# A two-layer decoder kernel: gates, convolution taps and triangular inverses by pairs of sequences instead of by halves of the heads

**Profiler page.** The page is one execution under the profiler, slowest core; times in us unless marked ns, Lnnn a source line. Parts: engine busy times, 40 slices in busy tenths (PEclk is TensorE's granted clock), DMA queues, the critical chain, the costliest instruction groups (busy, mean ns, idle before and its releaser), DMA issues. The chain is left out here.

```text
span 431.0 us, 7181 instructions; the slowest of 8 cores (426.0 to 431.0 us)
## 1 busy us (share of the span) xinstructions
PE 345.4 (80%) x2829; PEld 259.5 (60%) x2829; DVE 298.9 (69%) x668; ACT 193.6 (45%) x393; POOL 109.6 (25%) x96
## 2 busy tenths in 40 slices
PE   0869886989999999923172569995899899989995
PEld 0524764778888534401042569764678787768994
DVE  4497788684876695799999984988013636686653
ACT  0499443477762268613142212323233532449911
POOL 2017176851420119850030002220203501111000
PEclk9995897999999999985595555598599955789998
DMA  6998400000000000001000000000000000000000
GB/s 147 269 266 164 167 3 0 0 2 2 3 2 0 0 0 2 0 0 37 0 2 2 2 0 2 2 0 2 2 2 0 2 2 2 0 2 2 8 1 20
DMA packets 11117, 12.00 MB, mean 28 GB/s; under 512 B 3350, under 2 KB 8774, under 8 KB 11084
## 3 DMA queue, kind: packets, MB, share of 16 engines
q1 hardware_dynamic: 9420, 11.00, 9.7%
q10 hardware_dynamic: 1664, 0.54, 0.5%
HBM read 11.27 MB, written 0.27 MB: 27 GB/s over the span
## 5 line engine op out<-in xcount | busy, mean ns | idle before, releaser
L1073 POOL TENSOR_TENSOR delta_norm<-delta_norm,minus_half 128x8 f32<-128x8 f32 x8 | 13.3, 1665 | 108.1 <-DVE delta_norm L1125 108.1
L196 POOL TENSOR_TENSOR rstd<-spread,minus_half 128x1 f32<-128x1 f32 x24 | 13.7, 572 | 88.0 <-DVE spread L189 88.0
L858 PE MATMUL ps<-delta_wv,delta_xT 128*128 128x512 f32 x64 | 32.1, 648 | 0.2 <-ACT delta_ba L988 0.2
L1098 DVE TENSOR_TENSOR all_lanes<-ps,all_lanes 128x512 f32<-128x512 f32 x32 | 20.1, 692 | 6.5 <-POOL all_lanes L1066 4.3
L1066 POOL TENSOR_TENSOR all_lanes<-all_lanes,delta_beta 128x1024 f32<-128x1024 f32 x8 | 15.2, 1896 | 34.0 <-ACT all_lanes L1008 34.0
L1302 DVE TENSOR_TENSOR delta_x<-delta_x,delta_prod 128x30 f32<-128x30 f32 (+14 forms) x60 | 22.2, 370 | 1.9
L858 PEld LDWEIGHTS ps<-delta_wv,delta_xT 128*128 128x128 f32 x64 | 13.0, 213 | 15.1 <-issue 15.1
L1292 DVE TENSOR_TENSOR delta_prod<-delta_x 128x30 f32<-128x30 f32 (+14 forms) x60 | 19.9, 331 | 1.9
L952 PEld LDWEIGHTS ps<-all_lanes 128*128 128x128 f32 x128 | 19.9, 244 | 1.8 <-issue 0.8
L952 PE MATMUL ps<-all_lanes 128*128 128x64 f32 x128 | 20.7, 330 | 0.1
L1032 ACT ACTIVATE all_lanes<-ps 64x512 f32<-64x512 f32 x16 | 9.5, 592 | 23.8 <-PE ps L944 18.4
(11 more groups left out here) (290 smaller groups left out, 957.0 us busy)
## 6 DMA issues: line engine op xcount, KB each, us to landing
delta_wv<-in_L_attn_conv SPq DMA_DIRECT2D x4, 512.0 KB, 15.1
quant_n<-in_L_ffn_expert_w SPq DMA_DIRECT2D x1, 1024.0 KB, 8.0
early_context_wkv<-in_L_xattn_Wkv SPq DMA_DIRECT2D x1, 512.0 KB, 5.6
routed_w<-in_L_ffn_w1T SPq DMA_DIRECT2D x1, 512.0 KB, 5.1
routed_w<-in_L_ffn_w2T SPq DMA_DIRECT2D x1, 512.0 KB, 5.9
routed_w<-in_L_ffn_w3T SPq DMA_DIRECT2D x1, 512.0 KB, 6.1
early_delta_raw<-in_L_attn_WqkvT SPq DMA_DIRECT2D x2, 256.0 KB, 8.1
delta_wqk<-in_L_attn_WqkvT SPq DMA_DIRECT2D x1, 512.0 KB, 17.4
```

Source lines behind the costliest of these rows:

```text
L858: mm = nc.tensor.matmul(bank(T, b, 0), D_.xT[:, b, k:k + 128], D_.wv[:, k, 512 * h:512 * h + 512], start=(k == 0), stop=(k == 3))
L1098: mm = nc.vector.tensor_tensor(by_key_head(out[h][:, b, :, :])[:, :, r, :, :], product, by_key_head(D_.gd[h][:, b, :, :])[:, :, r, :, :], ...
```

**Timings so far.**

- time, median of 3 (lowest, highest): 432.35 us (431.74, 433.76)
- profiled execution: its time, span of the slowest core: 432.85 us, 431.0 us
- spans of the 8 cores: 426.0 to 431.0 us
- TensorE busy: 345.4 us (80%), 2829 matmuls
- VectorE busy: 298.9 us (69%), 668 instructions
- ScalarE busy: 193.6 us (45%), 393 instructions
- GpSimd busy: 109.6 us (25%), 96 instructions

**Computes.**

```python
x = x + L0_attn(ln(x))                  # attention in a window of 64
x = x + L0_xattn(ln(x), ctx, mask, ...)
x = x + L0_ffn(ln(x))                   # routed experts
x = x + L1_attn(ln(x))                  # the gated delta rule, below
x = x + L1_xattn(ctx, ctx, ln(x))
x = x + L1_ffn(ln(x))                   # quantised experts

def L1_attn(h):
    mixed = silu(depthwise_conv4(h @ W_qkv.T, conv_w))   # causal, 4 taps
    z, beta = h @ W_z.T, sigmoid(h @ W_b.T)
    g = -exp(A_log) * softplus(h @ W_a.T + dt_bias)
    q, k, v = split(mixed)               # q, k repeated for 16 heads, q * 64**-0.5
    def step(S, inp):                    # over the 128 positions
        q_t, k_t, v_t, g_t, b_t = inp
        S = S * exp(g_t)
        delta = (v_t - S^T k_t) * b_t
        S = S + outer(k_t, delta)
        return S, S^T q_t
    o = scan(step, 0, ...)
    h_ = o * silu(z)
    h_ = h_ * rsqrt(mean(h_*h_) + 1e-6) * norm_weight
    return h_ @ W_out.T
```

**Modification.**

- Gates, convolution and inverse chains are run once for sequences 0 and 1 and once for sequences 2 and 3 (`PAIRED`; upper-case letters in `MERGE` are the second pair), all 16 heads at a time. An inverse chain still has 32 systems for each partition and runs twice. The gates have 2 x 24 steps of half the width; each tap and projection becomes two operations of 256 columns.
- ScalarE gathers the diagonal 32x32 tiles of `n` into a compact buffer (`compact`), so that VectorE transposes it in one operation over 128 partitions (`spread`) instead of four over 32; `placed` too is one operation instead of four, and the zeroing of `nb` is gone.
- The 64x64 inverse is kept as two tiles (`turn`, `join`): a solve of 8 matmuls 64x64 becomes 8 of 32x32 and 8 of 64x32. ScalarE copies two bands more for each sequence and half (`settle`).
- The waits that spanned all sequences are narrowed to the pair where buffers allow, weights of the early stages change places, two small loads change queues, and all the step orders are new.

```diff
-        "scalar": "xT ba silu_v.0 silu_z.0 decay.0 decay.1 keep_q.0 join.0 keep_u0.0 keep_u1.0 square.0 keep_hT.0 "
-                  "silu_v.1 silu_z.1 keep_q.1 join.1 keep_u0.1 keep_u1.1 square.1 keep_hT.1",
+        "scalar": "xT ba silu_v.0 silu_z.0 decay.0 compact.0 decay.1 compact.1 settle.0 keep_q.0 join.0 keep_u0.0 keep_u1.0 square.0 keep_hT.0 "
+                  "silu_v.1 silu_z.1 settle.1 keep_q.1 join.1 keep_u0.1 keep_u1.1 square.1 keep_hT.1",
...
+PAIRED = {
+    "gates": {"vector": " ".join(f"gate.{k}" for k in range(GATES)), "scalar": "exps"},
+    "conv": {"tensor": " ".join(f"project.{k}" for k in range(4)),
+             "scalar": "tap3.0 tap3.1 silu.0 silu.1 tap3.2 tap3.3 silu.2 silu.3",
+             "vector": " ".join(f"tap{t}.{k}" for k in range(4) for t in (2, 1, 0))},
+    "inverse": {"vector": "spread diagonal " + " ".join(f"product.{k} update.{k}" for k in COLUMNS) + " turned placed"},
+}
 TOGETHER = {
-    "gates": {"vector": " ".join(f"gate.{k}" for k in range(GATES)), "scalar": "exps"},
-    "conv": {"tensor": "taps_ps " + " ".join(f"project.{c}" for c in range(8)),
-             "scalar": "taps " + " ".join(" ".join(f"tap3.{c}" for c in half) + " " + " ".join(f"silu.{c}" for c in half) for half in (range(4), range(4, 8))),
-             "vector": " ".join(f"tap{k}.{c}" for c in range(8) for k in (2, 1, 0))},
-    "inverse": {"vector": " ".join(f"spread.{h} diagonal.{h} " + " ".join(f"product.{h}.{k} update.{h}.{k}" for k in COLUMNS)
-                                   + f" turned.{h}" + ("" if h else " zeros") + f" placed.{h}" for h in HALVES)},
     "sizes": {"scalar": " ".join(f"size.{k}" for k in range(9))},
     "quant": {"vector": "borders decay.0 decay.1 decay.2 mask_keys scale.0 half.0 cut.0 split.0 split.1 split.2 split.3 decay.3 scale.1 half.1 cut.1",
-              "scalar": "sign.0 decay_exp sign.1 scale_out",
...
-CHUNKS = (0, 1, 4, 5, 2, 3, 6, 7)
+
+CHUNKS = (0, 4, 2, 6)
...
-    D_.nb, D_.xc, D_.qh = late("nb", [128, B * 8, 64]), late("xc", [128, B * 8, 32]), late("qh", [128, B * 8, 32])
+
+
+
+    nb_region = [T.mem.part(T.late_region, 8192 * p, 8192) for p in range(2)]
+    nb = [T.mem.within(nb_region[p], "delta_") for p in range(2)]
+    D_.turn, D_.join = ([nb[p](f"{n}{p}", [128, 32, 32]) for p in range(2)] for n in ("turn", "join"))
+    D_.compact = [T.mem.within(nb_region[p], "delta_")(f"compact{p}", [128, 32, 32]) for p in range(2)]
+    late = T.mem.within(T.mem.part(T.late_region, 16384, 5056), "delta_")
     D_.x, D_.prod = late("x", [128, 32, 32]), late("prod", [128, 240])
...
-                pe.wait_ge(*inverse.done("vector", f"turned.{h}"))
+                pe.wait_ge(*inverse.done("vector", "turned", b // 2))
                 for i in range(8):
                     for g in range(2):
-                        rows, down = slice(64 * g, 64 * g + 32), slice(64 * g + 32, 64 * g + 64)
-                        mm = nc.tensor.matmul(T.ps[b][down, 32 * i:32 * i + 32], D_.n[h][rows, b, i, down], D_.xc[rows, 8 * b + i, :],
+                        rows, down = even[g], odd[g]
+                        mm = nc.tensor.matmul(T.ps[b][down, 32 * i:32 * i + 32], D_.n[h][rows, b, i, down], joined(b, h)[rows, i, :],
                                               start=True, stop=True)
                 mm.then_inc(st.tensor[b], 1)
             return step
 
         def second(h):
             def step(b):
-                pe.wait_ge(*inverse.done("vector", f"placed.{h}"))
+                pe.wait_ge(*inverse.done("vector", "placed", b // 2))
                 pe.wait_ge(*st.done("scalar", f"keep_q.{h}", b))
                 if h:
                     pe.wait_ge(*st.done("vector", "add_x.0", b))
                 for i in range(8):
                     for g in range(2):
-                        rows, down = slice(64 * g, 64 * g + 32), slice(64 * g + 32, 64 * g + 64)
-                        mm = nc.tensor.matmul(T.ps[b][rows, 512 + 32 * i:544 + 32 * i], D_.qh[down, 8 * b + i, :], D_.nb[down, 8 * b + i, 32:64],
+                        rows, down = even[g], odd[g]
+                        mm = nc.tensor.matmul(T.ps[b][rows, 512 + 32 * i:544 + 32 * i], turned(b, h)[down, i, :], joined(b, h)[down, i, :],
                                               start=True, stop=True)
                 mm.then_inc(st.tensor[b], 1)
             return step
 
+        def solve(b, h, at):
+
+            upper, lower, rows = slice(at, at + 32), slice(at + 32, at + 64), slice(at, at + 64)
+            for i in range(8):
+                nc.tensor.matmul(T.ps[b][upper, 64 * i:64 * i + 64], turned(b, h)[upper, i, :], D_.v[upper, b, i, :], start=True, stop=True)
+            for i in range(8):
+                mm = nc.tensor.matmul(T.ps[b][lower, 64 * i:64 * i + 64], joined(b, h)[rows, i, :], D_.v[rows, b, i, :], start=True, stop=True)
+            mm.then_inc(st.tensor[b], 1)
+
         def solve0(h):
             def step(b):
                 pe.wait_ge(*st.done("scalar", f"silu_v.{h}", b))
                 pe.wait_ge(*st.done("scalar", f"join.{h}", b))
-                for i in range(8):
-                    mm = nc.tensor.matmul(T.ps[b][0:64, 64 * i:64 * i + 64], D_.nb[0:64, 8 * b + i, :], D_.v[0:64, b, i, :], start=True, stop=True)
-                mm.then_inc(st.tensor[b], 1)
+                solve(b, h, 0)
...
                 pe.wait_ge(*st.done("vector", f"sub.{h}", b))
-                for i in range(8):
-                    mm = nc.tensor.matmul(T.ps[b][64:128, 64 * i:64 * i + 64], D_.nb[64:128, 8 * b + i, :], D_.v[64:128, b, i, :], start=True, stop=True)
-                mm.then_inc(st.tensor[b], 1)
+                solve(b, h, 64)
...
-                    for other in range(B):
-                        act.wait_ge(*before.done("tensor", "z_ps", other))
+                    for sem, value in T.early_done[b // 2]:
+                        act.wait_ge(sem, value)
...
+        def compact(h):
+            def step(b):
+                act.wait_ge(*st.done("vector", f"n.{h}", b))
+                heads = slice(16 * (b % 2) + 8 * h, 16 * (b % 2) + 8 * h + 8)
+                for q in range(4):
+                    rows = slice(32 * q, 32 * q + 32)
+                    mm = nc.scalar.activation(D_.compact[b // 2][rows, :, heads], D_.n[h][rows, b, :, rows].rearrange("p i t -> p t i"), ACT.Copy)
+                mm.then_inc(st.scalar[b], 1)
+            return step
+
+        def settle(h):
+            def step(b):
+                act.wait_ge(*inverse.done("vector", "placed", b // 2))
+                for rows in odd:
+                    mm = nc.scalar.activation(joined(b, h)[rows, :, :], turned(b, h)[rows, :, :], ACT.Copy)
+                mm.then_inc(st.scalar[b], 1)
+            return step
+
         def keep_q(h):
             def step(b):
+                act.wait_ge(*st.done("scalar", f"settle.{h}", b))
                 act.wait_ge(*st.done("tensor", f"first.{h}", b))
-                for rows in (slice(32, 64), slice(96, 128)):
-                    mm = nc.scalar.activation(head(D_.qh, b)[rows, :, :], T.ps[b][rows, 0:256], ACT.Copy)
+                for rows in odd:
+                    mm = nc.scalar.activation(turned(b, h)[rows, :, :], T.ps[b][rows, 0:256].rearrange("p (i n) -> p i n", n=32), ACT.Copy)
                 mm.then_inc(st.scalar[b], 1)
             return step
 
         def join(h):
             def step(b):
                 act.wait_ge(*st.done("tensor", f"second.{h}", b))
-                for rows in (slice(0, 32), slice(64, 96)):
-                    mm = nc.scalar.activation(head(D_.nb, b)[rows, :, 32:64], T.ps[b][rows, 512:768].rearrange("p (i n) -> p i n", n=32), ACT.Copy)
+                for rows in even:
+                    mm = nc.scalar.activation(joined(b, h)[rows, :, :], T.ps[b][rows, 512:768].rearrange("p (i n) -> p i n", n=32), ACT.Copy)
                 mm.then_inc(st.scalar[b], 1)
...
-        def exps():
-            act.wait_ge(*st.done("vector", "gate.2"))
+        def exps(p):
+            _, beta, e, *_ = of_pair(p)
+            act.wait_ge(*st.done("vector", "gate.2", p))
             nc.scalar.activation(beta, beta, ACT.Exp, scale=-1.0)
-            nc.scalar.activation(e, e, ACT.Exp, scale=-1.0).then_inc(st.scalar[0], 1)
+            nc.scalar.activation(e, e, ACT.Exp, scale=-1.0).then_inc(st.scalar[p], 1)
         return {"exps": exps}
 
...
+            def step(p):
                 if k == 0:
-                    for b in range(B):
+                    for b in (2 * p, 2 * p + 1):
...
+                for c in range(2):
+                    chunk = CHUNKS[k] + c
+                    mm = nc.tensor.matmul(wide(p, k, c), D_.wqk[:, 128 * chunk:128 * chunk + 128], D_.xT[:, 2 * p:2 * p + 2, 3:131], start=True, stop=True)
+                mm.then_inc(st.tensor[p], 1)
...
+                for c in range(2):
+                    mm = nc.vector.scalar_tensor_tensor(out=part(p, k, c)[:, :, late:128], in0=wide(p, k, c)[:, :, 0:128 - late], scalar=tap(k, c, t),
```

(190 more changed lines are left out.)

146 lines of the change are left out of this document (60 added, 86 removed).

**Forecast.** VectorE was taken to bound 200 to 250 us, TensorE 300 to 350 us. 432 - 18 (VectorE) - 3 (early start) + 4 (solves) + 3 (chain copies) = 418 us, range 404 to 431.

**After the run.** The kernel now needs 8.2% more time.

| | before | after |
|---|---|---|
| time, median (lowest, highest) | 433.06 us (431.74, 445.37), 4 runs | 474.38 us (468.6, 491.05), 4 runs |
| ratio after / before | | 1.082, 95% interval 1.077 to 1.088: slower |
| span of the slowest core, profiled execution | 431.0 us | 467.1 us |
| TensorE busy, records | 345.4 us, 2829 | 387.5 us, 3101 |
| VectorE busy | 298.9 us | 296.4 us |

Executions in which one die ran at a lower clock than the other are left out of every ratio here; without them the changed kernel takes 468.6 and 468.9 us, some 35 us more than before.

The account below looks back on a forecast made before the run.

Parts of the forecast that it names:

- 4 us for the solves: 16 solves get 8 matmuls more each: 8 us on TensorE, about half where TensorE is the limit, so 4 us counted.
- 3 for copies on the chain: ScalarE: one gather and one settle copy on each pair's chain, about 3 us in all, added to the time.
- 21 us of gain: The two subtracted terms: 18 us off VectorE and 3 us from starting the first pair early.
- 18 of gain: All terms but the solves: 18 us off VectorE and 3 us for the early start, less 3 us of chain copies.
- The clock: TensorE's added solve matmuls cost more at the lower clock; said without a size of its own.
- The work taken from VectorE: Transposes fall from 30.4 to 8.4 us; with zeroing 24 us less; taps and gates add about 3 us each.
- VectorE's 18 us: Net 18 us off VectorE, nearly all in the stretch it bounds (200 to 250 us), so nearly all counts.
- the end, with two sequences in flight: Two sequences hide latencies less well than four, but the first pair's biased stage can fill in; no size given.
- The gather by ScalarE: 32 gathering copies, with 16 settling ones 18 us on ScalarE at 0.376 us each, mostly in idle time.
- starting the first pair early: First pair starts before sequences 2 and 3 are through the routed stage: some us more gain, 3 in the sum.
- The way to a slower kernel: Second pair's halves run serially behind the last inverse, TensorE waiting on ScalarE copies at low clock: 436 us; slower given 0.11.

**Why the prediction was wrong.**

**Main cause.** The kernel became 8.2% slower (ratio 1.077 to 1.088, some 35 us) mainly because each solve by 8 matmuls of 64x64 became one of 16 matmuls, 8 of 32x32 and 8 of 64x32, on an engine that sets the end. With the solves alone changed, the kernel before took 466.6 us, 33 us more; with them changed back (and 16 more ScalarE copies, which that form needs), the changed kernel took 442.5 us, 25.5 us less. Of the rest, 8.5 us came from small VectorE operations that stood still beside long GpSimd ones: with two of them moved as well, the kernel took 433.7 us, 0.35% above before; this is called the mended kernel below. What is left, pairing, gathering, placing and all other order, comes to 1.5 us: neither the gain that was forecast nor a loss of weight. The pairing was never run alone, so what it is worth by itself stays open.

The forecast was 418 us, 14 us less than before: 4 us for the solves, 3 for copies on the chain, and 21 us of gain. The 50 us between it and the measured time are, by these runs, some 21 us of solves beyond the 4 counted, 8.5 us of the stall, which was not in the sum, and some 20 us of gain that did not come: all else together gave 1.5 us of loss where the forecast had 18 of gain.

**The price of the solves was mis-sized (8 us forecast, half of it counted; 25 to 33 us measured).** The forecast took "x16" in the row of a solve, 1.07 us, for 16 matmuls, so that the eight added to each solve would take 0.5 us. It counts records, and an fp32 matmul leaves two: 64 matmuls of `solve1` stand as 128. The eight added to each solve take 1.01 us at the full clock and 1.84 us at half, so 16 solves cost 16 to 29 us more. Nor does a smaller tile make a matmul cheaper: eight of 32 rows took 1.01 us where eight of 64x64 took 1.07. The forecast also let half of the cost vanish off the path and priced it at the high clock. In fact TensorE is busy 49.31 of the 50 us from 300 to 350 us, so nearly all counts there, at a granted clock of 0.50.

**The clock was named as a risk and not summed.** Work that did not change (the output and carry steps) took 40.8 us of TensorE instead of 33.1, with as many records. With whole solves the stretch from 304 to 350 us was granted 0.69 instead of 0.50, so the solves' form is part of the reason for the low clock there. But the outputs and carries still took 39.0 us with whole solves and 40.3 us in the mended kernel, so in the new order most of their rise stays without the solves' new form (in the old order that form alone raised them to 37.8 us). That the low clock comes from a lack of large matmuls is not shown: with 48 of them added the clock stayed at 0.50 and the kernel took 476.0 us. What holds it down there is open.

**The work taken from VectorE was priced right, but VectorE did not end 18 us lower.** Transposes and zeroing fell by 26 us (24 forecast), taps rose by 3.2 us (3 forecast), gates by about 4 (3 forecast). But product and update steps of the inverse rose by 6.5 us and the two stalled steps by 7.7, and VectorE ended 2.5 us below before. The 6.5 us are of the same kind as the stall: in the first inverse ten of these steps took 0.99 to 1.91 us instead of 0.27 to 0.40, all beside the second pair's GpSimd steps, which the pairing puts there (GpSimd, then VectorE beside it and just behind it; start us, us):

```profile
212.62 4.51 POOL L1100 TENSOR_TENSOR all_lanes<-delta_upto,delta_gl 128x512 f32<-128x512 f32 x4 [29.08 <-DVE delta_beta L1221]
```

```profile
212.83 1.11 DVE L1330 TENSOR_TENSOR delta_prod<-delta_x 128x228 f32<-128x228 f32 x1
213.97 1.11 DVE L1340 TENSOR_TENSOR delta_x<-delta_x,delta_prod 128x228 f32<-128x228 f32 x1
215.12 1.11 DVE L1330 TENSOR_TENSOR delta_prod<-delta_x 128x220 f32<-128x220 f32 x1
216.26 1.11 DVE L1340 TENSOR_TENSOR delta_x<-delta_x,delta_prod 128x220 f32<-128x220 f32 x1
217.41 0.38 DVE L1330 TENSOR_TENSOR delta_prod<-delta_x 128x210 f32<-128x210 f32 x1
```

No run moved these GpSimd steps, so what they cost the kernel is not shown.

**That VectorE's 18 us lie nearly all in the stretch that it bounds, and so nearly all count, failed.** The second inverse used to need only the other half of the heads, whose inputs were nearly ready. Now it needs the second pair, which has its gates, taps, decays and gathers still ahead: its gathering transpose starts at 276.8 us instead of 242.9. Between 200 us and the last inverse VectorE idled 27 of 105 us, against 12 of 99 before. Most of that lies between the two inverses: of those 43.0 us VectorE is busy 19.8 and TensorE 39.2, with the first pair's solves and the second pair's projections, so VectorE no longer bounds that stretch. In the mended kernel, the first inverse ends at 224.0 us, 17.5 us earlier than before, but the last one at 293.2 us, only 6.3 us earlier.

**Nor is that gain kept.** The forecast put the end, with two sequences in flight, at nothing. From the last inverse to the end the mended kernel takes 138.4 us instead of 131.6. The rows of the output step's matmuls fit that (from:to, length, TensorE and weight loads busy with records, granted clock, DMA), the kernel before cut at its last inverse (299 us), then the mended kernel at its own (293 us):

```profile
299.00:431.00 132.00, 9.47 (x64) 9.08 (x64) 0.84 0.01 3
```

```profile
293.00:432.00 139.00, 18.60 (x89) 17.94 (x88) 0.81 0.01 3
```

Before, 64 of 128 records of it were still to come; in the mended kernel 89 (some are counted on both sides of the cut). More of the delta stage stands behind the last inverse.

**The gather by ScalarE was put mostly into idle time, at 0.376 us a copy.** It took 0.64 us a copy, 20.6 us in all. Alone in the kernel before it gained nothing (432.1 us): VectorE had 10 us less to do and waited 9.7 us for the copies. In the paired kernel with whole solves it is worth 7 us (450.1 us without it), and there VectorE waited 2.5 us for the copies. So its worth depends on the order around it; that it is what ScalarE has in its queue when the last `n` lands, which the forecast didn't look at, fits the waits and was not tested by itself.

**That starting the first pair early gains 3 us failed.** The first pair reached the delta stage at 127.0 us, later than the first sequence did before (121.0): two small operations took 3.08 and 5.14 us instead of 0.2 and 0.3, each until a GpSimd multiplication ended. By the Trainium skill, page "SBUF — State Buffer", section "SBUF: two separate sides", VectorE and GpSimd share one pair of SBUF ports as an exclusive lock: whichever starts first, a GpSimd operation or a VectorE one in a two-port mode or with two SBUF inputs (these only against a GpSimd operation that reads SBUF), holds it for the whole instruction, and the other waits. The trace agrees for the second, which has two SBUF inputs; the first is a cast, and whether it ran in a two-port mode no run shows. The ends coincide within 0.14 us, and with the two moved to where GpSimd is done or nearly done, they took 1.40 and 0.28 us, a third small step fell from 3.13 to 0.15 us, the delta stage began at 116.9 us and 8.5 us came back.

**The way to a slower kernel that the forecast named** was the second pair's two halves run serially behind the last inverse, with TensorE waiting on ScalarE copies at the low clock, 436 us. The place and the clock were right: from the last inverse to 350 us TensorE is granted 0.50. But it doesn't wait there (49.31 of 50 us busy); what fills it is above all solves, of which 31.1 us now lie behind the last inverse, and 10.8 us did before.

**What to carry to other kernels.**

Before pricing added matmuls from a row, compare its count with the number that the code issues, and price them at the clock of the stretch in which they land. Making tiles smaller saved nothing here, as the number of matmuls doubled, and a layout that is cheaper for one engine is to be priced on the engine that sets the end as well. Work taken off an engine counts only as long as that engine bounds the stretch in the new order. When steps are interleaved anew, look for small operations that suddenly take microseconds: they may stand beside a long operation of another engine.

**What the runs showed of the hardware.**

- Eight fp32 matmuls of 32 rows took 1.01 us and eight of 64x64 took 1.07 us at the full clock, 1.84 and 1.90 us at half: the tile's size hardly enters. The steps `first` and `second`, which join the 32x32 inverses and whose 32x32 matmuls alternate between two places of the array, took 0.99 us for 32 records at the half clock, each over 32 columns, where a solve's 16 records over 64 columns took 1.84 us: half the price for a column. By the Trainium skill, page "TensorEngine Tiling (Array Packing)", section "Key Properties", different tiles can load weights and multiply in parallel, which fits. The new solves issue all eight of one place and then all eight of the other; another order of them wasn't tried.
- VectorE operations of 16x128 took 3.08 and 5.14 us beside GpSimd multiplications of 4.04 and 5.03 us, and 0.2 and 0.3 us elsewhere. Steps of the inverse over 108 to 228 columns took 0.99 to 1.91 us beside GpSimd steps, and 0.27 to 0.40 us elsewhere.
- ScalarE's copy of 32x256 took 0.64 us where it reads elements of SBUF that lie 128 apart, 0.41 us from SBUF in plain order, and 0.376 us from PSUM. VectorE's transpose of 128x1024 took 1.25 us into the plain layout and 1.9 to 2.2 us into a turned one.
